# Routed expert rows: a sorted buffer and a combining stage, or a weighted, accumulating scatter into the output

## The edit

The combining stage goes. Routing stores each token's 16 expert weights behind its normalized row in DRAM (the row grows from 512 to 528 floats), and computes the shared expert for all 16 batches, so that the work on the index tables is cut into 13 groups in place of 5. The attention stage writes its residual, and routing the sum with the shared expert, straight into the output tensor. In the expert stage the rows buffer has 8 slots in place of 4 and keeps the weights until VectorE has multiplied the result by them as it leaves PSUM. GpSimd adds the result to the output rows in DRAM by an indirect DMA with addition, each one issued after the one before has landed. Places without a token go to 128 spare rows behind the output, zeroed in routing and cut off afterwards.

```diff
--- before.py
+++ after.py
-ROUTE_CONSTS = 7
+ROUTE_CONSTS = 8
 SHARED_PARTS = 2
...
@@ -1065,7 +1071,14 @@
             shared.first_loads(sp)
             for step in range(shared.vector_steps):
                 shared.transfers(sp, step)
+                if step == 4:
+                    sp.wait_ge(weight_ready, 1)
+                    sp.dma_start(weight_rows, weight[:]).then_inc(weight_stored, 16)
+                    sp.wait_ge(spill_zeroed, 1)
+                    sp.dma_start(T["spill"], spill[:]).then_inc(spill_stored, 16)
             sp.wait_ge(shared.base_stored, 16 * shared.count)
+            sp.wait_ge(weight_stored, 16)
+            sp.wait_ge(spill_stored, 16)
 
         @block.scalar
         def _(act):
...
@@ -1080,9 +1093,12 @@
                     pool.dma_start(dst[:, e, :], source[HEADS + e]).then_inc(shared_w_loaded, 16)
             nc.gpsimd.memset(all_ones[:], 1.0).then_inc(made, 1)
             nc.gpsimd.memset(earlier[:], 1.0).then_inc(constants_zeroed, 1)
-            for out, pattern, lane_step in ((lanes[:], [[1, P]], 0), (blocks[:], [[1, BLOCKS]], 0),
-                                            (token_parts[:, :, 0], [[1, NT]], 0), (token_parts[:, :, 1], [[0, NT]], 1)):
-                nc.gpsimd.iota(out, pattern=pattern, base=0, channel_multiplier=lane_step,
+            nc.gpsimd.memset(spill[:], 0.0).then_inc(spill_zeroed, 1)
+            for out, pattern, base, lane_step in ((lanes[:], [[1, P]], 0, 0), (blocks[:], [[1, BLOCKS]], 0, 0),
+                                                  (token_parts[:, :, 0], [[1, NT]], 0, 0),
+                                                  (token_parts[:, :, 1], [[0, NT]], 1, 1),
+                                                  (spare_row[:], [[0, 1]], NT * P + 1, 1)):
+                nc.gpsimd.iota(out, pattern=pattern, base=base, channel_multiplier=lane_step,
                                allow_small_or_imprecise_dtypes=True).then_inc(made, 1)
             nc.gpsimd.iota(step_no[:], pattern=[[1, BLOCKS]], base=0, channel_multiplier=0,
                            allow_small_or_imprecise_dtypes=True).then_inc(made, 1)
...
@@ -1110,7 +1126,7 @@
             nc.tensor.matmul(counts_ps[:, 1, :], all_ones[:], flat, start=True, stop=True).then_inc(counted, 1)
             shared.tensor_step(pe, 1, 1)
             shared.tensor_step(pe, 2, 0)
-            pe.wait_ge(places_ready, 1)
+            pe.wait_ge(places_split, 1)
             for g in range(GROUPS_OF_SETS):
                 for n in range(([0] + group_ends)[g], group_ends[g]):
                     pe.wait_ge(lane_hot_ready, n + 1)
...
@@ -1181,8 +1197,8 @@
             link(v.tensor_reduce(weight_sum[:], weight[:], AX_X, ALU.add))
             link(v.tensor_scalar(weight_sum[:], weight_sum[:], ROUTE_EPS, None, ALU.add))
             link(v.reciprocal(weight_sum[:], weight_sum[:]))
-            link(v.tensor_tensor(weight[:], weight[:], weight_sum[:].rearrange("p (t o) -> p t o", o=1).to_broadcast([P, NT, E]),
-                                 ALU.mult))
+            v.tensor_tensor(weight[:], weight[:], weight_sum[:].rearrange("p (t o) -> p t o", o=1).to_broadcast([P, NT, E]),
+                            ALU.mult).then_inc(weight_ready, 1)
 
 
             v.memset(same_expert[:, :, 1:NT], 1.0)
...
@@ -1216,7 +1232,6 @@
                 link(v.tensor_scalar(picked[:], rank[:], float(k), None, ALU.is_equal))
                 link(v.tensor_tensor(chosen_place[:], picked[:], place[:], ALU.mult))
                 link(v.tensor_reduce(place_k[:, k, :], chosen_place[:], AX_X, ALU.add))
-            v.tensor_copy(plan["place"][:], place_k[:]).then_inc(places_ready, 1)
             link(v.tensor_copy(place_part[:], place_k[:]))
             link(v.tensor_scalar(place_part[:], place_part[:], P - 1, None, ALU.bitwise_and))
             link(v.tensor_copy(lane_of[:], place_part[:]))
...
@@ -1225,12 +1240,6 @@
             dve.wait_ge(places_split, 1)
             shared.vector_step(dve, 6)
             shared.vector_step(dve, 7)
-
-            def choice_weight(k):
-
-                link(v.tensor_scalar(picked[:], rank[:], float(k), None, ALU.is_equal))
-                link(v.tensor_tensor(picked[:], picked[:], weight[:], ALU.mult))
-                link(v.tensor_reduce(plan["weight"][:, k, :], picked[:], AX_X, ALU.add))
 
             def block_hots(start, end):
 
...
@@ -1295,7 +1302,11 @@
                         link(v.tensor_copy(token_of[:], tokens_ps[:, 0, BLOCKS:2 * BLOCKS]))
                         link(v.scalar_tensor_tensor(out=token_high[:], in0=tokens_ps[:, 0, 0:BLOCKS], scalar=float(P),
                                                     in1=token_of[:], op0=ALU.mult, op1=ALU.add))
-                        link(v.tensor_copy(plan["token"][:], token_high[:]))
+                        link(v.tensor_scalar(spare[:], token_of[:], 0.5, spare_row[:, 0:1], ALU.is_lt, ALU.mult))
+                        link(v.tensor_scalar(token_high[:], token_high[:], 1.0, None, ALU.subtract))
+                        link(v.tensor_tensor(spare[:], spare[:], token_high[:], ALU.add))
+                        link(v.tensor_scalar(plan["token"][:], token_high[:], 0.0, None, ALU.max))
+                        link(v.tensor_copy(plan["row"][:], spare[:]))
 
 
 def stage_experts(nc, T, keep, plan):
...
@@ -1316,7 +1327,7 @@
 
         weights = sb("expert_weights", [P, 2, WEIGHT_SLOTS * W], F32R)
         ident = sb("ident2", [P, P])
-        rows = sb("rows", [P, 4, D])
+        rows = sb("rows", [P, TURNS, D + HEADS])
         rows_t = sb("rows_t", [P, 2, 2, D], F32R)
         silu_g = sb("silu_g2", [P, 2, F])
         hidden = sb("hidden", [P, 2, F])
...
@@ -1367,35 +1377,36 @@
 
             def load_rows(b):
 
-                at_least(pool, turned, b - 3)
-                pool.indirect_dma_start(rows[:, b % 4, :], None, xn2_rows,
+                at_least(pool, result_ready, b - TURNS + 1)
+                pool.indirect_dma_start(rows[:, b % TURNS, :], None, xn2_rows,
                                         bass.IndirectOffsetOnAxis(ap=plan["token"][:, b:b + 1], axis=0),
-                                        bounds_check=keep["tiles"] * P - 1, oob_is_err=False).then_inc(rows_loaded[b % 4], 16)
-
-            for b in range(3):
+                                        bounds_check=keep["tiles"] * P - 1,
+                                        oob_is_err=False).then_inc(rows_loaded[b % TURNS], 16)
+
+            def add_result(b):
+
+                pool.wait_ge(result_ready, b + 1)
+                if b:
+                    pool.wait_ge(stored[(b - 1) % 4], 16 * ((b - 1) // 4 + 1))
+                pool.indirect_dma_start(T["out"], bass.IndirectOffsetOnAxis(ap=plan["row"][:, b:b + 1], axis=0),
+                                        result[:, b % 4, :], None, bounds_check=keep["tiles"] * P + P - 1, oob_is_err=True,
+                                        compute_op=ALU.add).then_inc(stored[b % 4], 16)
+
+            for b in range(4):
                 load_rows(b)
             for b in range(WEIGHT_SLOTS):
                 load_weights(b)
             for b in range(BLOCKS):
-                if b + 3 < BLOCKS:
-                    load_rows(b + 3)
+                if b + 4 < BLOCKS:
+                    load_rows(b + 4)
                 if b + WEIGHT_SLOTS < BLOCKS:
                     load_weights(b + WEIGHT_SLOTS)
-
-        @block.sync
-        def _(sp):
-            def store(b, turn):
-                dst = sorted_y[bass.ds(b, 1)].rearrange("a p d -> (a p) d") if not isinstance(b, int) else sorted_y[b]
-                sp.wait_ge(result_ready, b + 1)
-                sp.dma_start(dst, result[:, turn, :]).then_inc(stored[turn], 16)
-
-            for b in range(4):
-                store(b, b)
-            with sp.Fori(1, BLOCKS // 4) as four:
-                for turn in range(4):
-                    store(4 * four + turn, turn)
+                if b >= 2:
+                    add_result(b - 2)
+            add_result(BLOCKS - 2)
+            add_result(BLOCKS - 1)
             for turn in range(4):
-                sp.wait_ge(stored[turn], 16 * (BLOCKS // 4))
+                pool.wait_ge(stored[turn], 16 * (BLOCKS // 4))
 
         @block.tensor
...
@@ -1452,7 +1463,7 @@
 
                 s = turn % 2
                 if more:
-                    turn_rows(b + 1, (turn + 1) % 4, 2 * rounds + (turn + 1) // 4 + 1)
+                    turn_rows(b + 1, (turn + 1) % TURNS, rounds + (turn + 1) // TURNS + 1)
                 up(b, turn, rounds + 1, 0)
                 turn_hidden(b - 1, 1 - s)
                 up(b, turn, rounds + 1, 1)
...
-            def result_out(b, turn, nth):
+            def result_out(b, turn, times_stored):
+
+                expert = entry(dve, 0, b, HEADS - 1)
                 dve.wait_ge(down_ready, b + 1)
-                at_least(dve, stored[turn], 16 * nth)
```

(138 more changed lines are left out.)

## The computation

```python
E, F = (16, 256)          # routed experts, their hidden size
G, TOPK_G, TOPK = (4, 2, 4)
...
weights, idx = _gate(x, w_gate)      # 4 of 16 experts for each token, weights that sum to 1
combine = (jax.nn.one_hot(idx, E, dtype=x.dtype) * weights[..., None]).sum(1)
g = jax.nn.silu(jnp.einsum('th,efh->tef', x, w1_e))
u = jnp.einsum('th,efh->tef', x, w3_e)
routed = jnp.einsum('tef,ehf,te->th', g * u, w2_e, combine)
shared = _swiglu(x, w1_s, w3_s, w2_s)          # hidden size 512, every token
return (routed + shared).reshape(shape)
...
x = x + _L0_xattn_ref(_layernorm(x, axis=-1), ctx_1024, mask_BxSxS2_bk0, ...)
x = x + _L0_ffn_ref(_layernorm(x, axis=-1), ...)
```

## Where the time went without the edit

| | us |
|---|---|
| kernel, median of three runs | 1961.02 (1959.96 to 1962.04) |
| span of the profiled execution | 1958.6 |
| of it routing, 830 to 1036 | 206.0 |
| of it experts, 1036 to 1763 | 727.0 |
| of it combining, 1763 to 1958.6 | 195.6 |
| TensorE busy in the whole span | 1762.5 (90%) |
| VectorE, ScalarE, GpSimd busy | 1212.9, 759.1, 719.1 |

### Profiler output for the unedited kernel

How to read it: one execution, slowest core, us unless ns; L and a number is a source line. 1 busy time by engine, 2 the same in 40 slices (tenths; PEclk the granted TensorE clock), 3 DMA queues, 4 the chain that set the end, 5 groups by cost and what they waited for, 6 DMA issues and landing times. The chain is left out here.

```text
span 1958.6 us, 37683 instructions
## 1 busy us (share of the span) xinstructions
PE 1762.5 (90%) x11140; PEld 1457.2 (74%) x11141; DVE 1212.9 (62%) x1893; ACT 759.1 (39%) x1164; POOL 719.1 (37%) x892
## 2 busy tenths in 40 slices
PE   5888999999999999667985999999999999997992
PEld 4677777887778877456974788888888888877982
DVE  4687777777777777399961444444444444445876
ACT  3656666666666666311111222222222222221110
POOL 2344333333333333208911222222222222207776
PEclk8999999999999999678997999999999999998996
DMA  4355454444454544441213555555556445538987
GB/s 158 124 207 196 174 176 162 162 162 162 166 174 175 175 150 181 184 182 44 87 54 118 180 197 206 180 172 174 172 186 224 172 172 172 180 143 310 312 275 225
DMA packets 104521, 343.82 MB, mean 176 GB/s; under 512 B 12544, under 2 KB 14592, under 8 KB 99072
## 3 DMA queue, kind: packets, MB, share of 16 engines
q1 hardware_dynamic: 77216, 211.87, 30.5%
q0 software_dynamic: 27232, 131.09, 20.0%
HBM read 610.30 MB, written 132.12 MB: 379 GB/s over the span
## 5 line engine op out<-in xcount | busy, mean ns | idle before, releaser
L63 PE MATMUL up_ps<-expert_weights,rows_t 128*128 x1728 | 469.2, 409 | 11.0 <-DMA expert_weights<-weights_low 10.3
L63 PEld LDWEIGHTS up_ps<-expert_weights,rows_t 128*128 128x128 f32 x1728 | 305.8, 190 | 66.1 <-issue 15.5
L1371 POOL DMA_INDIRECT rows<-xn_rows,token_of_place x144 | 145.5, 1010 | 223.0 <-PE rows_ps L1407 192.2
L63 PE MATMUL down_ps<-expert_weights,hidden_t 128*128 x864 | 222.4, 392 | 1.0 <-DVE hidden_t L1521 1.0
L730 DVE TENSOR_TENSOR probs<-probs,bound 128x1024 f32<-128x1024 f32 x128 | 175.4, 1402 | 67.6 <-ACT probs L548 65.7
L63 PE MATMUL attend_scores<-q_diag,k_t 128*128 128x512 f32 x768 | 200.1, 412 | 1.3 <-ACT probs L548 1.3
L63 PEld LDWEIGHTS down_ps<-expert_weights,hidden_t 128*128 128x128 f32 x864 | 158.6, 188 | 41.3 <-issue 1.3
L302 POOL TENSOR_TENSOR o_t<-o_all,o_t 128x256 fp32r<-128x256 f32 x64 | 47.0, 734 | 354.9 <-ACT o_t L577 354.9
L63 PEld LDWEIGHTS attend_scores<-q_diag,k_t 128*128 128x128 f32 x768 | 148.3, 198 | 33.1 <-issue 2.2
L297 POOL TENSOR_TENSOR expert_part_low<-expert_part,expert_part_high 128x1536 fp32r<-128x1536 f32 x36 | 144.8, 4022 | 75.2 <-ACT expert_part_high L582 75.2
L1602 POOL DMA_INDIRECT picked_rows<-sorted_y,place_of x128 | 145.6, 1138 | 71.8 <-issue 38.7
(11 more groups left out here) (189 smaller groups left out, 2978.2 us busy)
## 6 DMA issues: line engine op xcount, KB each, us to landing
expert_weights<-weights_high POOLq DMA_DIRECT2D x144, 1536.0 KB
expert_weights<-weights_low POOLq DMA_DIRECT2D x144, 1536.0 KB
sorted_y<-result SPq DMA_DIRECT2D x144, 256.0 KB, 2.1
expert_part<-in_w_experts SPq DMA_DIRECT2D x36, 768.0 KB, 6.4
weights_high<-expert_part_high SPq DMA_DIRECT2D x36, 768.0 KB, 3.3
weights_low<-expert_part_low SPq DMA_DIRECT2D x36, 768.0 KB, 4.0
ctx_in<-in_ctx_t SPq DMA_DIRECT2D x16, 512.0 KB, 3.8
x_in<-in_x SPq DMA_DIRECT2D x16, 512.0 KB, 6.1
```

The lines of the kernel that those rows point to most:

```text
L63: instruction = nc.tensor.matmul(out, left, right, start=(first and n == 0 and k == 0), stop=(last and n == len(pairs) - 1 and k == 2))
L1371: pool.indirect_dma_start(rows[:, b % 4, :], None, xn2_rows, bass.IndirectOffsetOnAxis(ap=plan["token"][:, b:b + 1], axis=0), bounds_check ...
```

## Measured

Change in run time: +9.1%.

| | us |
|---|---|
| before, median of four runs | 1961.48 (1959.96 to 1962.04) |
| after, median of four runs | 2140.39 (2139.89 to 2145.03) |
| ratio | 1.091 (95% interval 1.0897 to 1.0928) |

The change makes the kernel 9% slower. (The diff above prints the changed call of the routing stage twice; the kernel calls it once.)

What follows compares the result with a forecast made beforehand. The prediction took TensorE to bound the expert stage, with GpSimd's work and scatter landings hidden. It summed 1961 - 195.6 + 143 - 6 + 3 + 8 = 1913 us, range 1895 to 1962.

Steps and rivals of the forecast that it cites:

- The combining stage goes, -195.6 us: After the experts: the change removes the combining stage, which lasts 195.6 us, and puts its eight shared-expert batches into routing.
- Its shared work in routing adds 137 us: Routing: grows by the moved batches' 142.7 us of TensorE work, less about 6 us, from 206 to about 343 us.
- the 6 us forecast: Routing: with ten index tables a batch, not 26, TensorE rather than VectorE should bound it, giving back about 6 us.
- GpSimd's own work fits, at 4.4 to 4.8 us a block: Expert stage: GpSimd's present 3.3 us plus about 1.0 us for the scatter, estimated at 4.4 to 4.8 us a block.
- just inside: Expert stage: GpSimd's estimated 4.4 to 4.8 us a block was said to fit within the stage's 5.05 us a block.
- The landing is hidden, if a scatter lands like a gather in 3.5 us: Expert stage: each scatter must land before the next is issued; at a gather's 3.5 us this is hidden.
- The prediction's other side: Expert stage: scatters landing after 5.5 us or more set the block, adding 144 times 0.45 us; about 1985 us; slower: 0.17.
- 8 us for the last two scatters: End of the kernel: 8 us allowed for the last two scatters after the last result.
- 3 us for bursts of weights: Expert stage: 3 us allowed in the sum for bursts of weight traffic.

## Looking back

### Why the prediction was wrong

The prediction was 1913 us and a faster kernel; it is slower, at 2140.39 us. The main cause: the accumulating scatters go one at a time, and one takes 4.8 us to land and the next begins about 0.87 us after that, so a block of the expert stage takes 5.7 us where TensorE needs 4.81. With every second scatter sent to another tensor, so that two may be in flight, and all else the same, the kernel took 1951.5 us, 188.9 less; with the blocks stored in order and no scatter at all it took 1890.4.

The 250.0 us between the kernel without the scatter and the changed one divide in two, by a kernel that has the scatters but moves only 1/48 of the bytes of almost all weight loads (2031.8 us):

- 2031.8 - 1890.4 = 141.4 us: the serial chain, every block. From the first result block to the last it took 806.7 us in place of 691.1, 115.6 more; and from the last result to the end 28.3 us in place of 2.4, 25.9 more, as the last scatters still follow one another.
- 2140.4 - 2031.8 = 108.6 us: 16 blocks of 12.6 us on average in place of 5.7, when the 3 MB of weights of a new expert are on the DMA engines and a scatter lands only after up to 12.6 us. The chain has no slack from which this could be made up.

Point by point:

**The combining stage goes, -195.6 us.** Right.

**Its shared work in routing adds 137 us.** Right in its mechanism and 15 us too dear: routing went from 206.0 to 328.0 us, +122.0. TensorE's work grew by 129.1 us (164.2 to 293.4) and its idle time fell from 41.8 to 34.6, close to the 6 us forecast. The batches were charged 142.7 us, their time in the combining stage. But the eight more batches ran in a routing stage already under way: TensorE's granted clock averaged 0.94 of full speed there, against 0.86 in routing and 0.87 in combining before, and a matmul of the shared expert's second product took 404 ns on average, against 442 and 417.

**GpSimd's own work fits, at 4.4 to 4.8 us a block.** Right in its sum, not in its terms: with two scatters in flight a round of GpSimd took 4.66 us, but the scatter's issue was put at 1.0 us and takes 1.59. And "just inside" the block is not free: with two in flight and the weight loads still on GpSimd the kernel took 1951.5 us, with these on SyncE as well 1902.0 us, because only then could GpSimd follow a late scatter by the next after 3.25 us and catch up.

**The landing is hidden, if a scatter lands like a gather in 3.5 us.** This is the step that failed. It was wrong in three things. The landing: a scatter that adds took 4.8 us, one that only writes 2.7. The restart: a serial chain's period is landing plus about 0.87 us, which the sum left out. The yardstick: 5.05 us was 727 us divided by 144, with the stage's slow start in it, while steady blocks took 4.81. So the scatter had to land in under 4.81 - 0.87 = 3.94 us; a gather's 3.5 would have been hidden, 4.8 was not. The prediction's other side, that serial scatters set the block, came true at a landing below the 5.5 us named as its condition, and its time of 1985 us was far too low.

**8 us for the last two scatters.** Too little: from the last result to the end of the span it was 28.0 us, as the scatters had fallen behind and the last ones still went one at a time.

**3 us for bursts of weights.** Wrong, 108.6 us. The profile before had the sign: gathers that mostly landed after 3.5 us had a longest landing of 11.2 us. Then it cost nothing, as three more rows were loaded ahead and nothing waited for each landing in turn. In the new chain each such landing is waited out.

The late landings were first taken for a place in one queue: GpSimd's, behind the weights. With the weight loads issued by SyncE from its own queue the kernel took 2127.1 us, and the long blocks were still 11.0 to 13.1 us (11.9 on average, 12.6 with both in GpSimd's queue); with 1/48 of the bytes they were gone. It is the bytes and not the queue. The Trainium skill has, in "DMA: Bandwidth & Descriptors", section "Issuing engines are not separate DMA queues", that DMAs issued by different engines run on the same 16 DMA engines and interleave there. These two runs agree with it. The wait can't be dropped between scatters that may hold the same token: the Trainium skill, "DMA: Bandwidth & Descriptors", section "Rules for kernel authors", has that an accumulating DMA reads its destination and writes it later with nothing held in between, so that another write landing between is lost. No run here shows that, since rows of one token were never added by two scatters at once.

What stays open: why adding makes a scatter land 2.1 us later and take 0.56 us more to issue was measured, not explained. Nor was it tried to wait only where the order is needed: the list is sorted by expert and a token stands at most once under an expert, so two blocks of one expert have no output row in common but the spare ones, which are cut off.

### What to carry over

An operation that must wait for its predecessor to land has a period of landing plus restart, here 4.8 + 0.87 us, whatever else is overlapped; set that sum, with the landing of that very kind of DMA, against the steady period of the bottleneck engine (4.81), not against a stage's mean. If the chain is near the limit, every late landing is added to the time in full: read the maximum beside the median, and count how often it comes. Splitting the destination, so that neighbours need not be ordered, gave back 188.9 us here, though the two tensors would then have to be added, which was not measured.

### What the hardware showed

- An indirect scatter of 128 rows of 2 KB that adds in DRAM: 1.59 us of GpSimd, 4.8 us to landing. The same scatter without the addition: 1.03 and 2.7 us. A gather of 128 rows of 2,112 bytes: 1.05 us, and 4.2 us to landing beside the scatters, 3.4 beside plain scatters.
- From the landing of a GpSimd DMA to the start of the next that waited for it: 0.89 us in the middle of the stage (1606.32 to 1607.21), and 0.86 us in the last stretch (2098.98 to 2099.84), where GpSimd has nothing else to do. Twice about 2 us were seen: 1.9 in the block after a late landing (1630.22 to 1632.14), and 2.1 behind one with the weight loads on SyncE.
- Two accumulating scatters to different tensors, with up to two in flight, landed after 4.9 us in the median, against 4.8 one at a time.
- While 3 MB of weights are loaded a scatter landed up to 12.9 us after its issue with the loads in GpSimd's queue, and up to 12.7 us with them in SyncE's.
